# Agent-attention block on eight cores: every depthwise unit on TensorE, head pairs from one half, and bias tables prepared from smaller factors

### Which function is being tuned?

```python
B, C, H, W = (32, 256, 56, 56); HEADS, AG, GROUPS = (8, 49, 32); N = H * W; HEAD_DIM = 32; POOL = 7
xin = _gn(x)                                   # plain group norm
q = group_norm(conv1x1(xin, q_w), q_gw, q_gb)  # the same for k and v
at = q.reshape(B, C, 7, 8, 7, 8).mean(axis=(3, 5)).reshape(B, HEADS, HEAD_DIM, AG).transpose(0, 1, 3, 2)
pb1 = resize(an_bias, (HEADS, AG, H, W), 'bilinear').reshape(1, HEADS, AG, N)
pb2 = (ah_bias + aw_bias).reshape(1, HEADS, AG, N)
agent_attn = softmax(einsum('bhad,bhnd->bhan', at * scale, kh) + pb1 + pb2)
agent_v = einsum('bhan,bhnd->bhad', agent_attn, vh)
ab1, ab2 = ...                                 # the same from na_bias, ha_bias, wa_bias
q_attn = softmax(einsum('bhnd,bhad->bhna', qh * scale, at) + ab1 + ab2)
xo = einsum('bhna,bhad->bhnd', q_attn, agent_v)          # heads merged to C channels
xo = xo + depthwise_conv3x3(v, dwc_w) + dwc_b
return x + group_norm(conv1x1(xo, p_w), p_gw, p_gb)
```

### Which lines change?

The list of depthwise units for TensorE now holds all 14, and the product and sum code on ScalarE and GpSimd, the tap arrays and VectorE's joining add are gone. The two heads of a pair now come from one half instead of one from each, so that one matmul with a 64x128 block-diagonal weight (`M1`) makes a unit's agent scores, in place of two with 64 columns each; the padded copy `M1_PADDED` is gone, and the order of v's channels is permuted in the weights to fit. In the preparation the agent table is made from four 128x392 matmuls and 64 row-interpolation steps on VectorE; the loads, stores and waits are reordered, and ScalarE normalises the first half of the first x.

```diff
+COEFS = WINDOWS * ALL_AGENTS
 AGENT_COEFS = PAIRS * 2 * SLOT
-WINDOW_COEFS = AGENT_COEFS + ALL_AGENTS
-COEFS = WINDOWS * WINDOW_COEFS
+LINES = GRID * W
+AGENT_FACTORS = AGENT_COEFS + LINES + PAIRS * H
...
-DW_PE_CHUNKS = 7
-DW_POOL_CHUNKS = [2, 4, 6]
-DW_SLOTS = 6
-DW_UNITS = [(c, t) for c in range(CHUNKS) for t in range(HALVES)
-            if (c < DW_PE_CHUNKS if t else c not in DW_POOL_CHUNKS)]
-DW_STORED = [H + 2, ROWS * DW_PE_CHUNKS + 2]
-DW_TAPS = [(1, 1), (0, 0), (0, 1), (0, 2), (1, 0), (1, 2), (2, 0), (2, 1), (2, 2)]
-DW_SPLIT = 4
+DW_UNITS = [(c, t) for c in range(CHUNKS) for t in range(HALVES)]
...
-ZEROED = 7
-X_STATS_AFTER = 40
+ZEROED = 6
+FACTORS_FIRST = 2
+X_STATS_AFTER = 4 + 2 * SUBS * FACTORS_FIRST
+NORM_X_AFTER = 2 * SUBS * 3
+TABLE_STEPS = PAIRS * CELL
+STEPS_BEFORE_X = 5
 LOWEST = -3.0e38
+
+
+AGENT_PAIRS = [((g + e) % 2, e) for g in range(GROUPS) for e in range(IN_GROUP)]
+QUERY_PAIRS = [(t, j) for j in range(HALF_HEADS // 2) for t in range(HALVES)]
+
+
...
-        M1 = sb("agents_for_k", [P, HALVES, SLOT])
-        M1_PADDED = sb("agents_for_k_padded", [P, HALVES, IN_GROUP, SLOT])
+        PAR = sb("params", [P, 5 * 2 * HALVES + HALVES])
+        M1 = sb("agents_for_k", [P, HALVES, 2 * SLOT])
...
+
+        A_LINES = A_FACTORS + AGENT_FACTORS
+        AGENT_LINES = A[:, A_LINES:A_LINES + PAIRS * (GRID + 2) * W].rearrange(
+            "p (h g x) -> p h g x", h=PAIRS, g=GRID + 2)
+        A_TABLE = A_LINES + PAIRS * (GRID + 2) * W
+
+        AGENT_TABLES = [VT_FLAT[:, 0:CHUNKS * BLOCK].rearrange("p (c m) -> p c m", c=CHUNKS),
+                        KP[:, :, :].rearrange("p t n -> p (t n)").rearrange("p (c m) -> p c m", c=CHUNKS)]
+        QUERY_TABLE_OUT = [A[0:SUB, A_TABLE:A_TABLE + TABLE]]
+        QUERY_TABLE_OUT += [Q[0:SUB, :, :].rearrange("p t n -> p (t n)")[:, j * TABLE:(j + 1) * TABLE] for j in range(4)]
+        QUERY_TABLE_OUT += [BIAS[0:SUB, :, :].rearrange("p j m -> p (j m)")[:, j * TABLE:(j + 1) * TABLE] for j in range(2)]
 
...
@@ -379,38 +363,48 @@
             part = [c in p for p in EXP_PARTS[g]].index(True)
             return IN_GROUP * (len(EXP_PARTS[0]) * g + part) + e + 1
 
-        tables_stored = 16 * (BLOCKS + CHUNKS)
+        query_tables_stored, agent_tables_stored = 16 * CHUNKS, 16 * CHUNKS
+        table_steps = [2 * TABLE_STEPS // GROUPS + 1, 2 * TABLE_STEPS]
 
         block = ctx.enter_context(nc.Block())
 
 
         @block.sync
         def _(sp):
-            def load_x(i, c):
+            def load_x(i, c, again=True):
                 n = slice(c * CHUNK, (c + 1) * CHUNK)
-                sp.dma_start(X[:, :, n], x_v[i][:, :, n]).then_inc(x_loaded.sem, 16)
-
-            for w in range(WINDOWS):
+                sp.dma_start(X[:, :, n], x_v[i][:, :, n]).then_inc(x_loaded.sem if i or again else s_x_first[c], 16)
+
+            def load_factors(w):
                 n = slice(WINDOW * W * w, min(WINDOW * W * (w + 1), N))
-                m = slice(WINDOW_COEFS * w, WINDOW_COEFS * (w + 1))
-                for dst, src in ((TABLE_COEFS, a["bias_coefs"]), (TABLE_BASIS, a["basis"])):
-                    k = m if dst is TABLE_COEFS else n
-                    sp.dma_start(dst[:, k], src[:, k]).then_inc(s_factors[w], 16)
+                m = slice(ALL_AGENTS * w, ALL_AGENTS * (w + 1))
+                sp.dma_start(TABLE_COEFS[:, m], a["bias_coefs"][:, m]).then_inc(s_factors[w], 16)
+                sp.dma_start(TABLE_BASIS[:, n], a["basis"][:, n]).then_inc(s_factors[w], 16)
+
+            sp.dma_start(FACTORS, a["agent_factors"]).then_inc(s_agent_factors, 16)
+            for w in range(FACTORS_FIRST):
+                load_factors(w)
             for c in range(CHUNKS):
-                load_x(0, c)
-            for dst, src in ((CONST[:, :], a["constants"]), (PAR[:, :], a["params"]), (DWC[0:DW_K, :], a["taps"]),
-                             (WT[:, :, :, :], a["weights"].rearrange("p (j k o) -> p j k o", j=4, k=HALVES))):
-                sp.dma_start(dst, src).then_inc(s_const, 16)
-
-
-            for n in range(BLOCKS):
-                c, g = n // GROUPS, n % GROUPS
-                sp.wait_ge(s_bev, IN_GROUP * (n + 1))
-                sp.dma_start(b1_dram[CHUNKS * g + c], AGENT_TABLE_OUT[CHUNKS * g + c]).then_inc(s_table_out, 16)
+                load_x(0, c, again=False)
+                if c == CHUNKS // 2:
+                    for dst, src in ((CONST[:, :], a["constants"]), (PAR[:, :], a["params"]), (DWC[0:DW_K, :], a["taps"])):
+                        sp.dma_start(dst, src).then_inc(s_const, 16)
+            for w in range(FACTORS_FIRST, WINDOWS):
+                load_factors(w)
+            sp.dma_start(WT[:, :, :, :], a["weights"].rearrange("p (j k o) -> p j k o", j=4, k=HALVES)).then_inc(
+                s_weights, 16)
+
+
             for c in range(CHUNKS):
-                sp.wait_ge(s_bev, UNITS + SUBS * (c + 1))
-                sp.dma_start(b2_dram[c], QUERY_TABLE_OUT[c]).then_inc(s_table_out, 16)
-            sp.wait_ge(s_table_out, tables_stored)
+                sp.wait_ge(s_bev, PAIRS + SUBS * (c + 1))
+                sp.dma_start(b2_dram[c], QUERY_TABLE_OUT[c]).then_inc(s_query_out, 16)
+            for g in range(GROUPS):
+                sp.wait_ge(s_agent_table, table_steps[g])
+                for c in range(CHUNKS):
+                    sp.dma_start(b1_dram[CHUNKS * g + c], AGENT_TABLES[g][:, c, :]).then_inc(s_agent_out[g], 16)
+            sp.wait_ge(s_query_out, query_tables_stored)
+            for g in range(GROUPS):
+                sp.wait_ge(s_agent_out[g], agent_tables_stored)
 
             def load_again(i, c):
...
-            for h in range(2):
-                norm_x(h)
-
-
-            pool.wait_ge(s_const, 16 * 4)
+            norm_x(1)
+
...
                         shift(c + 2)
-                    for chunk, k in pool_taps(c):
-                        if k:
-                            n = pool_sum(chunk, k)
-                            pool.wait_ge(dw_product.sem, dw_product.at(i, n + 2 + DW_POOL_CHUNKS.index(chunk)))
-                            if k > 1:
-
-                                pool.wait_ge(dw_pool.sem, dw_pool.at(i, n))
-                            to, _, _ = tap_views(pool_sums(chunk), 0, k, ROWS * chunk, ROWS)
-                            product, _, _ = tap_views(DW_PRODUCTS[:, n % DW_SLOTS, :], 0, k, ROWS * chunk, ROWS)
...
@@ -608,17 +590,24 @@
         def _(act):
             for s, credit in ((cv_free.sem, 2), (tr_free[0].sem, 1), (tr_free[1].sem, 1)):
                 act.sem_inc(s, credit)
-            act.wait_ge(s_rows_zero, 1)
-            for n in range(UNITS):
-                c, g, e = n // (GROUPS * IN_GROUP), n // IN_GROUP % GROUPS, n % IN_GROUP
-                act.wait_ge(s_bmm, n + 1)
-                act.copy(AGENT_TABLE_OUT[CHUNKS * g + c][:, e * CHUNK:(e + 1) * CHUNK],
-                         TABLE_BANKS[n % len(TABLE_BANKS)][:, 0:CHUNK]).then_inc(s_bev, 1)
+            for h in range(PAIRS):
+
+                act.wait_ge(s_bmm, h + 1)
+                lines = TABLE_BANKS[h % len(TABLE_BANKS)][:, 0:LINES].rearrange("p (g x) -> p g x", g=GRID)
+                act.copy(AGENT_LINES[:, h, 1:GRID + 1, :], lines)
+                act.copy(AGENT_LINES[:, h, 0, :], lines[:, 0, :])
+                act.copy(AGENT_LINES[:, h, GRID + 1, :], lines[:, GRID - 1, :]).then_inc(s_bev, 1)
             for u in range(TILES):
                 c, s = u // SUBS, u % SUBS
-                act.wait_ge(s_bmm, UNITS + u + 1)
+                if u == NORM_X_AFTER:
+                    act.wait_ge(gn_ab.sem, gn_ab.at(0, 0))
+                    for t in range(HALVES):
+                        x = X[:, t, 0:N // 2]
+                        act.activation(x, x, ACT.Identity, bias=AB[:, GN_X, 1, t:t + 1],
+                                       scale=AB[:, GN_X, 0, t:t + 1]).then_inc(x_norm[0].sem, 1)
+                act.wait_ge(s_bmm, PAIRS + u + 1)
                 act.copy(QUERY_TABLE_OUT[c][:, s * ALL_AGENTS:(s + 1) * ALL_AGENTS],
...
 
-                def depthwise_products(c):
-
-                    for chunk, k in pool_taps(c):
-                        if k == 0:
-
-
-                            act.wait_ge(av_done.sem, av_done.at(i, BLOCKS))
-                            j = DW_POOL_CHUNKS.index(chunk)
-                            if j >= 2:
-                                act.wait_ge(y_free[0].sem, y_free[0].at(i, DW_POOL_CHUNKS[j - 2] + 1))
-                            to, rows, tap = tap_views(pool_sums(chunk), 0, k, ROWS * chunk, ROWS)
-                            act.activation(to, rows, ACT.Identity, bias=dwc_b[:, 0:1], scale=tap).then_inc(dw_product.sem, 1)
-                            continue
-                        n = pool_sum(chunk, k)
-                        if n >= DW_SLOTS:
-
-                            act.wait_ge(dw_pool.sem, dw_pool.at(i, n - DW_SLOTS + 1))
-                        to, rows, tap = tap_views(DW_PRODUCTS[:, n % DW_SLOTS, :], 0, k, ROWS * chunk, ROWS)
```

(142 more changed lines are left out.)

97 lines of the change are left out of this document (41 added, 56 removed).

### What did one profiled run look like?

How to read it: one execution, slowest core, us unless ns; L and a number is a source line. 1 busy time by engine, 2 the same in 40 slices (tenths; PEclk the granted TensorE clock), 3 DMA queues, 4 the chain that set the end, 5 groups by cost and what they waited for, 6 DMA issues and landing times.

```text
span 919.0 us, 17415 instructions; the slowest of 8 cores (896.0 to 919.0 us)
## 1 busy us (share of the span) xinstructions
PE 846.5 (92%) x6816; PEld 452.3 (49%) x6816; DVE 598.5 (65%) x1426; ACT 479.9 (52%) x887; POOL 385.6 (42%) x228
## 2 busy tenths in 40 slices
PE   6999989989999899999999998999899998989981
PEld 3555545644445454655444544564454544564540
DVE  0438676688449865659715887669844987667635
ACT  4743356556536234655554635655653635665644
POOL 1152201476914600258661550138691450138870
PEclk9999999999999987888889999999999999999996
DMA  9983765564606684365630669457460668547413
GB/s 270 358 281 71 194 166 158 129 155 115 170 2 195 177 240 155 95 146 126 161 102 7 214 169 305 135 118 176 103 171 1 211 174 274 170 117 185 124 31 141
DMA packets 64850, 144.64 MB, mean 157 GB/s; under 512 B 6064, under 2 KB 54960, under 8 KB 63616
## 3 DMA queue, kind: packets, MB, share of 16 engines
q1 hardware_dynamic: 64768, 143.52, 55.8%
HBM read 106.01 MB, written 37.49 MB: 156 GB/s over the span
## 4 chain that ended last, share of the span: by engine, by line
PE 68%; DVE 12%; ACT 8%; issue 4%; POOL 4%; DMA 4%; SPq 0%; ACTq 0%; DVEq 0%; POOLq 0%
PE conv L1164 32%; PE sum L1334 8%; PE turn L1252 4%; PE score L1241 4%; PE sum L1241 3%; PE turn L1315 3%; DMA sb_bias<-query_bias_table 3%; PE score L1206 3%; ACT sb_scores L673 3%; PE turn L1184 3%; PE conv L1266 2%; PE sum L1353 2%; POOL sb_scores L577 2%; DVE sb_query_sums L1032 1%; DVE sb_scores L911 1%
## 5 line engine op out<-in xcount | busy, mean ns | idle before, releaser
L1164 PE MATMUL conv<-sb_x_norm,sb_weights 128*128 128x448 f32 x672 | 262.9, 548 | 0.0
L1164 PEld LDWEIGHTS conv<-sb_x_norm,sb_weights 128*128 128x128 f32 x672 | 128.1, 192 | 122.3 <-issue 119.1
L571 POOL TENSOR_TENSOR sb_scores<-sb_scores,sb_query_maxima 112x1568 f32<-112x1568 f32 x28 | 80.0, 2859 | 198.1 <-DVE sb_query_maxima L923 171.2
L627 ACT COPY sb_k_then_projection<-conv 128x448 f32<-128x448 f32 x112 | 59.6, 532 | 159.7 <-PE conv L1164 159.7
L577 POOL TENSOR_TENSOR sb_scores<-sb_scores,sb_query_sums 112x1568 f32<-112x1568 f32 x28 | 80.1, 2859 | 100.1 <-DVE sb_query_sums L1033 53.5
L597 POOL TENSOR_TENSOR sb_v_by_position<-sb_v_by_position 128x440 f32<-128x440 f32 (+1 forms) x96 | 108.8, 1133 | 10.6 <-POOL sb_v_by_position L597 0.4
L1334 PE MATMUL sum<-sb_v_by_position,sb_depthwise_diagonals 128*32 128x440 f32 (+1 forms) x1056 | 111.0, 566 | 0.3 <-DMA sb_v_by_position<-v_rows 0.3
L816 DVE BATCH_NORM_STATS2 sb_chunk_stats<-sb_k_then_projection 128x6 f32<-128x448 f32 x112 | 65.2, 618 | 51.3 <-ACT sb_k_then_projection L627 51.2
L1164 PE MATMUL conv<-sb_scores,sb_weights 128*128 128x448 f32 x224 | 95.8, 573 | 0.0
L911 DVE TENSOR_TENSOR sb_scores<-score,sb_bias 112x392 f32<-112x392 f32 x112 | 57.3, 554 | 54.6 <-PE score L1206 25.8
L549 POOL TENSOR_TENSOR sb_k_then_projection<-sb_k_then_projection,sb_scores 128x896 f32<-128x896 f32 x21 | 43.8, 2090 | 98.5 <-ACT sb_k_then_projection L638 63.4
(11 more groups left out here) (113 smaller groups left out, 1219.7 us busy)
## 6 DMA issues: line engine op xcount, KB each, us to landing
sb_v_by_position<-v_rows SPq DMA_DIRECT2D x132, 224.0 KB, 4.5
sb_bias<-query_bias_table SPq DMA_DIRECT2D x28, 686.0 KB, 7.0
sb_x_norm<-agent_bias_table SPq DMA_DIRECT2D x40, 448.0 KB, 7.2
sb_x_norm<-x SPq DMA_DIRECT2D x35, 448.0 KB, 5.5
v_rows<-sb_v_padded SPq DMA_DIRECT2D x32, 406.0 KB, 6.4
out<-sb_k_then_projection SPq DMA_DIRECT2D x28, 448.0 KB, 2.9
sb_scores<-x SPq DMA_DIRECT2D x21, 448.0 KB, 4.8
sb_bias<-agent_bias_table SPq DMA_DIRECT2D x16, 448.0 KB, 7.4
```

The source lines that it names most:

```text
L571: pool.tensor_tensor(t2, t2, QM[0:SUB, c % 2, :].unsqueeze(2).broadcast_to([SUB, SUBS * HEADS, AGENTS]), ALU.subtract).then_inc(q_sub.sem, 1)
L1164: last = pe.matmul(CV[(n + t) % 2][:, 0:CHUNK], WT[:, j, k, t * P:(t + 1) * P], rhs(k), start=(k == 0), stop=(k == HALVES - 1))
```

### How fast was the old version?

| what | value |
|---|---|
| time before, median of 2 runs | 941.84 us (932.62 and 951.06) |
| profiled execution, its time | 920.76 us |
| its span (slowest core) | 919.0 us |
| spans of the cores | 896.0 to 919.0 us |
| mean granted TensorE clock, core 0 | 0.950 |
| TensorE busy | 846.5 us, 92% |
| VectorE, ScalarE, GpSimd busy | 598.5, 479.9, 385.6 us |
| DMA | 144.64 MB, mean 157 GB/s |

### What did the forecast say?

TensorE was taken to bound the kernel wherever the change acts, except parts of the preparation shared with loads and ScalarE's copies. Terms of -15, -12, +25 and -6 summed to -8 us; forecast 930 us, range 908 to 950.

### Did it help?

The edit saved 2.6% of the run time.

| what | before | after |
|---|---|---|
| time, median | 948.41 us (10 executions, 915.13 to 985.67) | 910.89 us (13 executions, 892.86 to 966.45) |
| ratio of the quicker executions of each | 1 | 0.974 (0.968 to 0.981) |
| ratio in a later set, side by side on one chip, all eight cores undisturbed | 1 (901.86 to 904.36 us, 6) | 0.989 (0.987 to 0.991) (892.12 to 897.5 us, 4) |
| median span of a core without a long stretch at a granted clock of 0.81, same set | 897.0 us (72 cores) | 887.5 us (40 cores) |

A pair of cores can be held at a granted clock of 0.81 for some 160 us, which costs it about 20 us; cores without such a stretch are called undisturbed here, and stages and medians are compared on them.

A forecast was written before the change was run, and what follows sets the result against it.

The forecast's parts named there:

- preparation -15: Before the first convolution: half of 56 table tiles go, so it starts at 35 us instead of 50.08; -15 us.
- agent scores -12: Interleaved stage: a padded pair of units takes 0.9 us instead of 1.8, then VectorE binds; about 3 us an image, -12.
- depthwise units +25: Loop: twelve more units are 33 us of TensorE; chunks 4 and 6 pay in full, chunk 2 in part; +25 us.
- GpSimd's relief -6: Loop: GpSimd, busy 33.51 of 44 us, is freed, shortening the softmax chain of early chunks and the last image; -6 us.
- VectorE then binds: Interleaved stage: VectorE, busy 11.75 of 16 us, will bind next and limit the gain to about 3 us an image.
- The first group's stage, said to give nothing: Agent scores of the first group: already paced by VectorE, so the change gives nothing there.
- the price of chunk 2's unit: Loop, chunk 2: the added depthwise unit, at 2.8 us of TensorE, is paid only in part.
- TensorE bounds the loop from chunk 3 on: Loop from chunk 3 on: TensorE is busy 42.53 of 44 us, so chunks 4 and 6 pay in full.
- some 16 us of loads ahead of the statistics: Preparation: about 5 MB of loads remain ahead of the statistics of x, some 16 us at 317 GB/s.
- reach no later wait: Preparation and v convolution: the 64 VectorE steps mostly hide behind 22 us of v convolution and delay nothing later.
- a busier TensorE would be granted a lower clock: Whole kernel: part of the slow case, with unpaired row tiles and twelve units paid in full; about 955 us.

### Why the prediction had the right direction, with two terms too large

The forecast was 930 us with a range of 908 to 950, from a sum of -8 us: preparation -15, agent scores -12, depthwise units +25, GpSimd's relief -6. The kernel took 910.89 us, inside the range, and the ratio was 0.974. Run side by side on one chip, with executions and cores that had no long stretch at a granted clock of 0.81 (undisturbed ones, below), it is 0.989 (0.987 to 0.991), a median core of 887.5 us against 897.0: -9.5 us. The forecast sum of -8 us lies close to that by luck: the preparation gave about 8 us less than forecast, and the depthwise units cost about 8 us less. The step from 948.41 to 910.89 us is not the change's alone, as the 0.81 stretches fell differently in the two kernels' executions. The forecast's own chances favoured a change within 2% (0.57), which is what the comparison on one chip shows; the 0.974 is the outcome to which it gave 0.31. A small slip besides: 8 us off 941.84 is about 934 us, and the forecast made 932 and then 930 of it.

**Main cause.** The kernel is faster since TensorE makes the second group's agent scores without zero-padded weights, and since the preparation is shorter; together these outweigh what the extra depthwise units cost. With the scores put back to matmuls of 64 columns, padded for the second group, a median core took 901.0 us instead of 887.5: they are worth 13.5 us, or 12.5 if each is measured from the kernel before on its own chip. With only the fourteen depthwise units on TensorE, the kernel before went from 898.0 to 908.7 us: they cost 10.7 us. What is left of -9.5 for the preparation is -9.5 + 13.5 - 10.7 = -6.7 us. A second way uses one chip alone: the kernel with the scores put back differs from the one with only the fourteen units by the preparation and the order of the heads, and took 901.0 us against 908.7, -7.7. The traces agree: a median core reached its first convolution 10 us earlier and its first agent score 6.0 us earlier. The preparation has no run of its own that isolates it.

**Agent scores: predicted -12, measured -12.5 to -13.5.** The step was that two matmuls with 64 rows each, on the two row halves and into two banks, run side by side, so that TensorE needs 0.9 us for a pair of units instead of 1.8, and that VectorE then binds at about 3 us saved an image. The first half held: a pair of padded units stands in the timeline with 1.72 us and the new pair with 1.02 us, and the interleaved stage fell from 33.5 to 30.2 us. The second half did not. VectorE does not bind: in the part of the new stage that holds the scores TensorE is busy 13.24 of 13.6 us and VectorE 10.73. Six pairs there at 0.6 to 0.7 us less are about 4 us (an estimate from the timeline's 1.66 to 1.72 and 1.02 us), and that part did shrink from 17.4 to 13.6 us. So the 3 us an image came out nearly right for a reason that the trace does not bear out. The first group's stage, said to give nothing, gave 0.6 us an image (11.8 to 11.2). Its pair of units took TensorE 0.98 us before, with eight records on tiles of 32 rows, and 1.0 us now, so the halved records are not the reason; VectorE's two copies into the padded weight, 0.58 us in that stage, are gone, which is as much, but no run took them out alone. The records, 573 to 588 ns each, are busy only 252 ns each (56.4 us over 224), so they run side by side. The Trainium skill, TensorEngine Tiling (Array Packing), section Gotcha 1: PSUM Pressure, says that different row tiles write to different PSUM banks; the trace agrees, as half of the 224 records write to each of two banks.

**Depthwise: predicted +25 and -6 for the relief, measured +10.7 together.** The step that failed is the price of chunk 2's unit, put at a part of its 2.8 us in each image beside two paid in full, and the cost of the old way, put at 6 us for GpSimd alone. Twelve more units do cost TensorE 31 us: it is busy 93.0 + 53.1 us for 56 units and 73.0 + 42.1 us for 44, on undisturbed cores of the runs with the fourteen units and with the three left out. But only 21.8 us of time were paid. In images 0 to 2 the step from chunk 2 to 3 belongs to VectorE: with the units left out altogether it took 12.7 us in image 1 with VectorE busy 12.39, and with the extra TensorE unit 13.1. In the last image it went from 10.3 to 12.4 us, so there that unit is paid too. The unit of chunk 4 was paid in full (12.6 to 14.8 us). And the old way was no free ride: leaving its units out took 11.1 us off the kernel before. In image 1 the step from chunk 3 to 4 took 14.7 us before and 13.4 us in each of the three kernels without the old way (the kernel after, the fourteen units alone, the units left out), with VectorE busy 12.60 us and then 10.55 to 10.57. The chain of waits of the kernel before runs through VectorE there. Its joining add takes 0.61 us, and three of its small operations take about 1.0 us each and end with one of GpSimd's adds; in the kernel with the fourteen units the same operations take 0.16 us. Core 7 of before, then core 3 of the kernel with only the fourteen units:

```profile
413.06 0.61 DVE L1042 TENSOR_TENSOR sb_scores<-sum,sb_v_by_position 128x448 f32<-128x448 f32 x1
...
416.22 1.05 DVE L834 TENSOR_TENSOR sb_group_variance<-sb_group_stats,sb_squares 128x2 f32<-128x2 f32 x1
```

```profile
416.13 3.70 POOL L597 TENSOR_TENSOR sb_v_by_position<-sb_v_by_position 128x440 f32<-128x440 f32 x3
```

```profile
417.81 0.16 DVE L834 TENSOR_TENSOR sb_group_variance<-sb_group_stats,sb_squares 128x2 f32<-128x2 f32 x1
```

That these waits and the joining adds make up the 11.1 us is read from the traces; no run took one of them away alone. In all, TensorE's +21.8 us less the old way's 11.1 is the +10.7. That TensorE bounds the loop from chunk 3 on was right for chunks 4 to 6 and wrong for the step from 3 to 4.

**Preparation: predicted -15, measured about -7.** The first convolution was put at 35 us; it started at 38.4. The forecast put some 16 us of loads ahead of the statistics; with VectorE's table steps moved behind the statistics, the last chunk of x landed at 21.75 us and the first convolution still came only at 36.5. Behind the statistics, eight query tiles on TensorE (26.4 to 34.5 us) and ScalarE's normalisation (35.0 to 38.2 us) come one after the other; four more tiles overlap with the normalisation. The first four of the eight ran at half the clock, which no term of the forecast held: TensorE had stood idle for 6.1 us before the sums of the statistics, and from 24.9 to 31.8 us it was granted 0.51. Four records took 2.79 us there and 1.36 us behind it, so this cost about 2.7 us of the 3.4 that the forecast missed. Each of the 24 cores in the three traces of the kernel after has such a stretch of 7 to 10 us in its preparation, and in the kernel before, whose TensorE does not pause there once it has started, the clock is 1.00. The window and the chain of waits of the kernel after (core 1):

```profile
24.90:31.80 6.90, 5.97 (x11) 3.26 (x12) 5.43 (x27) 1.46 (x3) 1.60 (x1) 0.51 1.01 408
```

```profile
26.39 2.79 PE score L1155 x4
...
31.79 1.36 PE score L1155 x4
...
35.00 3.18 ACT sb_x_norm L606 x2
...
38.43 27.30 PE conv L1164 x72
```

The claim that the table steps "reach no later wait" failed as well. They make VectorE late (busy 63.75 of 75.2 us in the convolutions of image 0, after 47.07 of 72.6), so GpSimd's normalisation of q began 56.9 us after the first convolution and not 53.9 us, and TensorE stood 2.1 us before the first query scores, which it didn't before. GpSimd's own rows, before (core 7) and after (core 1), from the timeline, with the idle time and its releaser at the end:

```profile
102.49 5.89 POOL L565 TENSOR_SCALAR sb_q<-sb_q,sb_scale_and_shift 128x3136 f32<-128x3136 f32 x2 [19.91 <-DVE sb_agents_for_q L953]
```

```profile
95.36 5.89 POOL L557 TENSOR_SCALAR sb_q<-sb_q,sb_scale_and_shift 128x3136 f32<-128x3136 f32 x2 [19.91 <-DVE sb_agents_for_q L962]
...
101.35 1.03 PE L1207 MATMUL score<-sb_agents_for_q,sb_q 64*112 64x98 f32 x16 [2.11 <-issue]
```

That the table steps are what makes VectorE late is read from the order of its work and from its busy time; no run took them away. On most cores this pause costs more than its 2.1 us. On 18 of the 24 cores of the kernel after the granted clock is 0.5 for 3.4 us behind it, and these are the 18 that lose 4.3 to 4.6 us before the first agent score; the 6 without it lose 2.6. The eight records of a convolution behind the pause, on core 1 (clock 1.00) and on core 0 (0.51):

```profile
102.31 3.27 PE L1164 MATMUL conv<-sb_x_norm,sb_weights 128*128 128x448 f32 x8
```

```profile
104.53 4.91 PE L1164 MATMUL conv<-sb_x_norm,sb_weights 128*128 128x448 f32 x8
```

**The lower clock.** The prediction feared that a busier TensorE would be granted a lower clock. TensorE did not become busier: it is busy 92% of the span in both. Long stretches at 0.81 hit 17% of the pairs of cores of after and 18% of before in the largest set, so the fear wasn't borne out. Where the kernel after did get a lower clock, it was behind pauses of TensorE, as told above: the mean granted clock of an undisturbed core is 0.982 after and 0.9865 before in that set (medians). The share of pairs with a long stretch is no property of the kernel alone; it changes from chip to chip (2 of 28 pairs, 16 of 28 and 8 of 44, all of the kernel before). The step from 0.989 to the 0.974 of the first set fits executions in which before had such a stretch and after had none; the core clocks of before are on record for one of them alone. Whether after runs into them somewhat less often isn't settled.

### What carries over to other kernels?

Price work moved onto the busiest engine stage by stage: a unit costs its full time only in a step where that engine is the last one waited for, and here one of three units an image fell under VectorE's 12.4 us in three of four images. Price the place that the work leaves in the same way: adds on an "idle" engine cost 11 us here, with a joining add in VectorE's order and small VectorE operations that ended only with GpSimd's. Look for weights padded with zeros to 128 rows: replacing them by pairs on the two row halves, in two banks, took a pair of units from 1.7 to 1.0 us and was the largest single gain, while halving the records of tiles of 32 rows, which already ran side by side, left TensorE's 1.0 us as it was. A preparation that is made shorter can leave TensorE pauses that were not there, and with them stretches at half the clock: here about 2.7 us ahead of the first convolution and 1.8 us behind it. When executions scatter by several per cent, compare cores by granted clock before believing a ratio.

### What did the runs show of the hardware?

A granted clock of 0.81 comes in stretches of about 160 us, on both cores of a pair (0 and 1, 2 and 3, ...) within 0.3 us of each other, and then ends with TensorE still busy. Core 4 of the kernel before (columns: stretch, length, busy time of TensorE's matmuls, its weight loads, VectorE, ScalarE and GpSimd, granted clock, DMA share, GB/s):

```profile
311.60:317.40 5.80, 5.80 (x17) 2.90 (x16) 5.52 (x14) 1.77 (x4) 4.34 (x2) 1.00 0.93 244
317.40:478.30 160.90, 155.69 (x1476) 85.00 (x1475) 101.30 (x221) 84.47 (x156) 71.54 (x41) 0.81 0.55 151
478.30:533.50 55.20, 53.22 (x182) 26.31 (x182) 39.53 (x99) 26.57 (x49) 20.44 (x9) 1.00 0.31 101
```

It lies between the two levels of 1.2 and 2.4 GHz that the rows at 0.51 and 1.00 show, and costs a core about 20 us: in the first set of the kernel after, the 24 cores with a mean clock of 0.945 to 0.952 have a median of 907.9 us, and the undisturbed ones 887.5. The Trainium skill, TensorE: Matmul & The Clock Gate, section Seeing it yourself, tells of a third clock state of 13/16, or 81.2%, that takes the whole die and is held while the load lasts. The level agrees with the traces; the reach and the end don't, since here pairs of cores enter it alone and leave it under load, and the measurement decides.

In the run with VectorE's first table steps moved behind the statistics, TensorE stood almost idle for 7.5 us, its clock fell, and the stretch began on all eight cores 7 us after it was busy again; all 24 core executions had one, against 14 of 40 of the kernel after on that chip. An order that gained 1.9 us at its own place so went with about 20 us or more lost on every core, of which some 7 us are the pause itself. That the pause brings the stretch on fits these rows, but no run here put the pause in by itself, so it is not shown.

A small operation of VectorE, on 128x2 or 128x4 values (the aggregates of the statistics left out), takes at most 0.17 us when no instruction of GpSimd is at work (377 of them on core 7 of the kernel before). Of the 59 that overlap with one there, 39 are as short, and 20 take 0.4 to 2.4 us, 27.3 us together; each of these 20 ends within 0.03 us of an instruction of GpSimd. With only the fourteen units on TensorE, which takes adds away from GpSimd, 8 such long ones are left, with 18.0 us (core 3).
